# Gated cross-attention block in f32: bias products over ready sums, joined weight loads, shared centring, low halves of the last piece on VectorE, and a new order of calls

## The chip, the cores and the metric

The kernel runs on one core of one Trainium2 chip. The metric is the device time in microseconds of one execution. Three runs of the kernel before took 256.83, 257.38 and 257.5 us; the median is 257.38. All times in the profile come from one further execution, taken by the hardware profiler, which took 256.96 us.

Engines are named TensorE (PE in the rows, PEld for its weight loads), VectorE (DVE), ScalarE (ACT), GpSimd (POOL) and SyncE (SP, which here only issues DMAs).

## The reference

All of it is f32. x has 4 batches of 1024 rows of 256; the context has 4 batches of 154 rows of 256.

```python
q = layernorm(x) @ Wq.T + bq
k = ctx @ Wk.T + bk
v = ctx @ Wv.T + bv
scores = q @ k.T / 16              # 1024 x 154 per batch
scores = keep only the 32 largest of each row, others -inf
x = x + tanh(g_xattn) * ((softmax(scores) @ v) @ Wo.T + bo)
h = relu(layernorm(x) @ W1 + b1)   # 1024 wide
x = x + tanh(g_ffn) * (h @ W2 + b2)
```

## The kernel before

The 4096 rows of x are cut into 8 groups of 512 rows (four tiles of 128); a batch is two groups. Each group has two pieces p of two tiles for attention and for the FFN; the FFN pieces are numbered u = 0 to 15.

**Setup.** The query and key weights are folded into one matrix: fold_queries (L234) makes Wk' Wq in two row blocks m, with the key bias as one more column. Its rows are centred (centre_queries, L850: mean by bn_stats and bn_aggr, then a subtraction, all on VectorE), so that the layer norm of x needs only the row's reciprocal deviation later. make_keys(h, m) (L253) multiplies the folded matrix with the context, h = 0 for the first batch and h = 1 for the other three (462 columns). A part of the score that belongs to a context row alone is made by bias_scores(h) (L266): a column u (u_col) is widened to 128 equal columns on ScalarE (widen_u, L625), and two f32 products, one for each half of the 256 dimensions, sum u times context into all 128 rows. In the same way Wv and Wo are folded (fold_values, L276), and the value bias is made by widening bv (widen_bv, L631) and two products (fold_value_bias, L282). values_of(n) (L289) makes the values; the last 26 rows of the batches ("rests", n = 1 and n = 5) get the bias by one more f32 product with one partition (L311), which puts it in one extra row for each batch.

**Attention of a piece.** scores (L314, f32), then on VectorE scale_scores (L880), four rounds of max and match_replace (L897), and pick (L912), which multiplies the exponentials (exps on ScalarE, L686) with a mask of what was taken and sums them. ScalarE copies the last columns (copy_rest, L694), TensorE transposes the picks (L332), ScalarE rounds them to fp32r (pt_to_hi, L701), VectorE makes the low part (pt_to_lo, L922), TensorE multiplies with the values (attend, L351). VectorE adds x and makes statistics (residual, L928), GpSimd normalises (normalise_x2, L1167), TensorE transposes (transpose_x2n, L369), ScalarE and VectorE make high and low parts (x2nt_to_hi, x2nt_to_lo).

**FFN of a piece.** f32 products are made of three fp32r products (high by high, high by low, low by high). ffn_in(u, c) (L381) has six matmuls of 256 columns for one of eight blocks c; ScalarE applies relu twice (L712), once rounded; GpSimd makes the low part (hid_to_lo, L1189); ffn_out(u, c) (L414) has six matmuls that add into PSUM. In the last piece, last_ffn_out (L435) finishes tile by tile, and last_output (L961) stores each tile by itself.

Every engine runs its calls in the order in which the program lists them, and waits with semaphores. The lists of TensorE (L446 to L614), ScalarE (L720 to L835), VectorE (L973 to L1078) and GpSimd (L1196 to L1287) are written out by hand for groups 0 to 2, and a loop `for g in range(2, GROUPS - 1)` covers the other five rounds. SP issues all loads but the first batch's context (which ScalarE issues) from L190 on, in this order: wk, wq, first half of x_t of group 0, x of group 0, second half of x_t, value weights, small inputs, W1, the other context, x_t and x of group 1, W2.

Of the kernel before, what the change touches and what calls it, by code (L numbers as in the profile page):

```python
# [28 lines left out]
def gated_block(nc, x, x_t, w_k, w_q, ctx_t, w_vo, small, w1, w2, out):  # L29
# [4 lines left out]
    with stack:  # L34
# [9 lines left out]
        wk_in = sb("wk_in", [P, KD, D + 1])  # L44
        wq_in = sb("wq_in", [P, KD, D + 1])
# [5 lines left out]
        u_wide = sb("u_wide", [P, KD, P])  # L51
        bv_wide = sb("bv_wide", [P, KD, P])
# [78 lines left out]
        k_loaded, q_loaded, vo_loaded, small_loaded = sem("k_loaded"), sem("q_loaded"), sem("vo_loaded"), sem("small_loaded")  # L131
# [9 lines left out]
        u_wide_made, bv_wide_made = sem("u_wide_made"), sem("bv_wide_made")  # L141
        mt_ps_made, mt_step, u_made = sem("mt_ps_made"), sem("mt_step"), sem("u_made")
# [3 lines left out]
        sbias_ps_made, sbias_made = sem("sbias_ps_made"), sem("sbias_made")  # L146
        wvo_ps_made, wvo_made, bv_scaled, bo_scaled = sem("wvo_ps_made"), sem("wvo_made"), sem("bv_scaled"), sem("bo_scaled")
# [17 lines left out]
        last_y_made = sem("last_y_made")  # L165

# [3 lines left out]
        def _(sp):  # L170
# [19 lines left out]
            sp.dma_start(wk_in[:], w_k).then_inc(k_loaded, 16)  # L190
            sp.dma_start(wq_in[:], w_q).then_inc(q_loaded, 16)
            sp.dma_start(xt_in[0][:, :, 0:2 * P], x_t[0, :, :, 0:2 * P]).then_inc(first_xt_loaded, 16)
            load_x(0)
# [32 lines left out]
        def _(pe):  # L226
# [7 lines left out]
            def fold_queries(m):  # L234

                if m == 0:
                    pe.wait_ge(k_loaded, 16)
                    pe.wait_ge(q_loaded, 16)
# [14 lines left out]
            def make_keys(h, m):  # L253
                lo, hi = PIECES[h]
                if h == 0 and m == 0:
                    pe.wait_ge(mt_step, 3 * KD)
# [9 lines left out]
            def bias_scores(h):  # L266
                lo, hi = PIECES[h]
                if h == 0:
                    pe.wait_ge(u_wide_made, 1)
                else:  # L270
# [3 lines left out]
                last.then_inc(sbias_ps_made, 1)  # L274

            def fold_values(m):  # L276
                pe.wait_ge(vo_loaded, 16)
                for k in range(KD):
# [3 lines left out]
            def fold_value_bias():  # L282
                pe.wait_ge(bv_wide_made, 1)
                pe.wait_ge(key_bias_made, 1)
                for k in range(KD):
                    last = mm(y_ps[0][:, 0:D], bv_wide[:, k, :], wo_t[:, k, :], start=k == 0, stop=k == KD - 1)
                last.then_inc(wvo_ps_made, 1)

            def values_of(n):  # L289
# [16 lines left out]
                if is_rest:  # L306

                    if n == 1:
                        pe.wait_ge(rest_row_made, 2)
                        pe.wait_ge(vo_bias_made, 1)  # L310
                    last = mm(dst, rest_row[:], vo_bias[0:1, :], start=False, stop=True)  # L311
# [102 lines left out]
            def ffn_out(u, c):  # L414
# [14 lines left out]
                pe.wait_ge(hid_lo_made, KF * u + c + 1)  # L429
# [5 lines left out]
            def last_ffn_out():  # L435

                pe.wait_ge(hid_hi_made, KF * LAST + KF)
                for j in (2, 3):
                    for c in (KF - 2, KF - 1):
                        hid_hi_products(LAST, c, j)  # L440
                        if j == 2:
                            pe.wait_ge(hid_lo_made, KF * LAST + c + 1)
# [18 lines left out]
            make_keys(1, 0)  # L461
            make_keys(1, 1)
            attend(0, 0)
            scores(1, 0)
            values_of(2)
            bias_scores(1)
            values_of(3)
            transpose_x2n(0, 0)
            scores(1, 1)
# [5 lines left out]
            ffn_out(0, 0)  # L475
            ffn_in(0, 2)
            attend(0, 1)
            ffn_in(0, 3)
            ffn_in(0, 4)
            ffn_out(0, 1)  # L480
# [848 lines left out]
```

## Time and profile before

| | |
|---|---|
| runs | 256.83, 257.38, 257.5 us |
| profiled execution | 256.96 us, of which the span from first to last instruction is 255.1 us |
| TensorE busy | 249.6 us, 2018 matmuls |
| GpSimd busy | 177.6 us |
| VectorE busy | 170.7 us |
| ScalarE busy | 151.9 us |
| one subtraction of hid_to_lo on GpSimd | 0.746 us, 128 of them |
| one relu instruction on ScalarE | 0.475 us, 256 of them |

An f32 matmul stands in the trace as two instructions, so a call of two f32 products is a group of four ("x4"). Busy times of TensorE hold a modelled drain, so neighbouring matmuls overlap in the rows; the distance of two starts is what a matmul costs in a row of them. A row of the timeline gives the start, the duration, the instruction, and in brackets the idle time of its engine just before it and what ended that. A transfer has its issue in the timeline (SPq) and its time from issue to landing in the list of DMA issues.

### The profile page before, as it was taken

How to read it: one execution, taken by the hardware profiler on the slowest of the kernel's cores; microseconds unless marked ns; L12 is line 12 of the kernel's file. 1: busy time of each engine (PE TensorE's matmuls, PEld its weight loads, DVE VectorE, ACT ScalarE, POOL GpSimd, SP SyncE). 2: the span in 40 equal slices, each digit the busy share in tenths (PEclk: the TensorE clock that was granted, in tenths of full speed). 3: DMA queues.
4: the chain of work that ended last, by engine and by line, in shares of the span. 5: the costliest groups of instructions: out<-in, count | busy, mean ns of one | idle time of the engine just before them, and what ended most of it. 6: DMA issues, size and time to landing. Idle time of an engine off the chain costs nothing.

```text
span 255.1 us, 6002 instructions
## 1 busy us (share of the span) xinstructions
PE 249.6 (98%) x2018; PEld 243.1 (95%) x2018; DVE 170.7 (67%) x733; ACT 151.9 (60%) x385; POOL 177.6 (70%) x273
## 2 busy tenths in 40 slices
PE   7999999999999999999999999999999999999995
PEld 6877789999999999999999999999999999999994
DVE  1798899985997299498747887498748587511001
ACT  2476686656667374665746664566646575655561
POOL 3457799995998873679456982698556944696552
PEclk9999999999999999999999999999999999999999
DMA  7992204002500231001500070001100110002011
GB/s 204 401 418 109 82 1 122 12 3 82 167 0 4 76 131 44 1 4 58 189 3 0 3 242 10 0 3 41 44 3 0 44 41 4 0 0 86 0 44 41
DMA packets 7022, 17.30 MB, mean 68 GB/s; under 512 B 816, under 2 KB 2384, under 8 KB 6736
## 3 DMA queue, kind: packets, MB, share of 16 engines
q1 hardware_dynamic: 6720, 16.77, 18.5%
q8 instruction: 16, 0.26, 0.4%
q10 hardware_dynamic: 272, 0.16, 0.2%
q14 instruction: 14, 0.11, 0.1%
HBM read 12.44 MB, written 4.19 MB: 65 GB/s over the span
## 4 chain that ended last, share of the span: by engine, by line
PE 93%; DVE 2%; DMA 1%; ACT 1%; issue 1%; POOL 0%; POOLq 0%; SPq 0%; ACTq 0%; DVEq 0%
PE y_ps L412 12%; PE z_ps L397 12%; PE z_ps L395 11%; PE y_ps L407 11%; PE y_ps L408 11%; PE z_ps L396 11%; PE sc_ps L328 6%; PE pt_ps L347 3%; PE att_ps L366 2%; PE att_ps L365 1%; PE att_ps L363 1%; PE att_ps L364 1%; PE pt_ps L377 1%; DMA wq_in<-w_q 1%; PE att_ps L377 1%; PE z_ps L262 1%
## 5 line engine op out<-in xcount | busy, mean ns | idle before, releaser
L1193 POOL TENSOR_TENSOR hid_lo<-hid,hid_hi 128x256 fp32r<-128x256 f32 x128 | 93.2, 746 | 34.9 <-ACT hid L718 33.6
L717 ACT ACTIVATE hid_hi<-z_ps,small_in 128x256 fp32r<-128x256 f32 x128 | 60.8, 475 | 57.7 <-PE z_ps L397 56.8
L395 PE MATMUL z_ps<-x2nt_hi,w_hi 128*128 128x256 f32 x256 | 73.1, 285 | 0.0
L397 PE MATMUL z_ps<-x2nt_hi,w_lo 128*128 128x256 f32 x256 | 71.5, 279 | 0.0
L396 PE MATMUL z_ps<-x2nt_lo,w_hi 128*128 128x256 f32 x256 | 71.1, 278 | 0.0
L407 PE MATMUL y_ps<-w_hi,hid_hi 128*128 128x256 f32 x248 | 65.7, 287 | 0.0
L408 PE MATMUL y_ps<-w_lo,hid_hi 128*128 128x256 f32 x248 | 64.4, 281 | 0.0
L718 ACT ACTIVATE hid<-z_ps,small_in 128x256 f32<-128x256 f32 x128 | 60.8, 475 | 0.0
L412 PE MATMUL y_ps<-w_hi,hid_lo 128*128 128x256 f32 x248 | 50.4, 282 | 0.4 <-POOL hid_lo L1193 0.4
L395 PEld LDWEIGHTS z_ps<-x2nt_hi,w_hi 128*128 128x128 f32 x256 | 48.3, 189 | 0.2 <-issue 0.2
L396 PEld LDWEIGHTS z_ps<-x2nt_lo,w_hi 128*128 128x128 f32 x256 | 48.3, 189 | 0.0
L397 PEld LDWEIGHTS z_ps<-x2nt_hi,w_lo 128*128 128x128 f32 x256 | 48.1, 188 | 0.0
L407 PEld LDWEIGHTS y_ps<-w_hi,hid_hi 128*128 128x128 f32 x248 | 46.7, 188 | 0.4 <-issue 0.3
L408 PEld LDWEIGHTS y_ps<-w_lo,hid_hi 128*128 128x128 f32 x248 | 46.7, 188 | 0.0
L412 PEld LDWEIGHTS y_ps<-w_hi,hid_lo 128*128 128x128 f32 x248 | 38.3, 188 | 0.6 <-POOL hid_lo L1193 0.6
L909 DVE MATCH_REPLACE8 left<-top,left 128x154 f32<-128x154 f32 x96 | 28.3, 302 | 0.0
L905 DVE MAX8 top<-left 128x8 f32<-128x154 f32 x96 | 25.5, 306 | 0.2
L937 DVE SCALAR_TENSOR_TENSOR x<-att_ps,inv_denom,x_ring 128x256 f32<-128x256 f32 x32 | 14.0, 479 | 16.0 <-PE att_ps L366 15.8
L1187 POOL TENSOR_TENSOR x<-x,b_pair 128x512 f32<-128x512 f32 x16 | 20.6, 1299 | 0.1
L328 PE MATMUL sc_ps<-keys,xt_in 128*128 128x154 f32 x128 | 19.4, 295 | 0.0
L1170 POOL TENSOR_SCALAR norm<-mv 128x2 f32<-128x2 f32 x16 | 3.1, 193 | 23.3 <-DVE mv L946 23.1
L924 DVE TENSOR_TENSOR pt_lo<-pt_ps,pt_hi 128x256 fp32r<-128x256 f32 x16 | 6.8, 423 | 18.3 <-ACT pt_hi L705 18.2
(132 smaller groups left out, 408.4 us busy)
## 6 DMA issues: line engine op xcount, KB each, us to landing
x_ring<-x SPq DMA_DIRECT2D x8, 512.0 KB, 5.1
out<-x SPq DMA_DIRECT2D x15, 256.0 KB, 3.1
xt_in<-x_t SPq DMA_DIRECT2D x7, 512.0 KB, 3.6
w_in<-w SPq DMA_DIRECT2D x2, 1024.0 KB, 10.5
wvo_in<-w_vo SPq DMA_DIRECT2D x1, 513.0 KB, 6.7
xt_in<-x_t SPq DMA_DIRECT2D x2, 256.0 KB, 5.7
ctx_in<-ctx_t SPq DMA_DIRECT2D x1, 462.0 KB, 9.1
stacked<-values SPq DMA_DIRECT2D x9, 32.0 KB, 2.4
```

Of the source, the lines that this page charges most:

```text
L328: last = mm(sc_ps[p][:, t * S:(t + 1) * S], xt_in[n % 2][:, k, rows], keys[:, k, at:at + S], start=k == 0, stop=k == KD - 1)
L395: mm(dst, w1_hi[:, k, cols], hi[:, k, toks], start=k == 0, stop=False)
L396: mm(dst, w1_hi[:, k, cols], lo[:, k, toks], start=False, stop=False)
L397: last = mm(dst, w1_lo[:, k, cols], hi[:, k, toks], start=False, stop=k == KD - 1)
L407: mm(ffn_sum(u, j), hid_hi[:, c % RING, rows], w2_hi[:, c, :], start=opens, stop=False, skip_group_check=True)
L408: mm(ffn_sum(u, j), hid_hi[:, c % RING, rows], w2_lo[:, c, :], start=False, stop=False, skip_group_check=True)
L412: return mm(ffn_sum(u, j), hid_lo[:, c % RING, rows], w2_hi[:, c, :], start=False, stop=c == KF - 1, skip_group_check=True)
L717: func(hid_hi[:, c % RING, :], z_ps[c % 2][:, 0:2 * P], ACT.Relu, bias=b1[:, c:c + 1]).then_inc(hid_hi_made, 1)
L718: func(hid[:, c % RING, :], z_ps[c % 2][:, 0:2 * P], ACT.Relu, bias=b1[:, c:c + 1]).then_inc(hid_made, 1)
L905: nc.vector.max(top[:, j, 8 * r:8 * r + 8], score[:, j, :] if r == 0 else left[:, j, :]).then_inc(topk_step, 1)
L909: nc.vector.match_replace(left[:, j, :], top[:, j, 8 * r:8 * r + 8], score[:, j, :] if r == 0 else left[:, j, :], TAKEN).then_inc(topk_ste ...
L1193: nc.gpsimd.tensor_tensor(hid_lo[:, slot, :], hid[:, slot, :], hid_hi[:, slot, :], ALU.subtract).then_inc(hid_lo_made, 1)
```

## The change

1. **Score bias.** widen_u goes. ScalarE multiplies the context's first half of the dimensions with u (weigh_ctx); for the first batch VectorE multiplies the second half and adds (add_first_ctx), for the others ScalarE multiplies it too and GpSimd adds (add_other_ctx). One product with ones then sums over the partitions.
2. **Value bias.** widen_bv goes. ScalarE weighs both halves of Wo by bv (weigh_wo), GpSimd adds them (add_wo), and one product with ones remains. The finished bias is split into a high part (ScalarE, value_bias_to_hi) and a low part (GpSimd, value_bias_to_lo), and the rests get it by two fp32r products in place of one f32 product.
3. **Weights joined.** wk and wq come in one DMA; the load of x of group 0 goes ahead of both halves of x_t.
4. **Centring shared.** For row block 0 VectorE makes only the negated mean, ScalarE subtracts it and copies u.
5. **normalise_second.** One of the two tiles of normalise_x2(0, 0) goes from GpSimd to VectorE.
6. **Last low halves.** The eight hid_to_lo of the last piece go from GpSimd to VectorE (last_hid_to_lo).
7. **Order.** The lists of all four engines are rearranged, in the part written out by hand and in the loop.

The new functions and the changed order near the start (the order of later calls is cut):

```diff
+            sp.dma_start(wkq_in[:], w_kq).then_inc(kq_loaded, 16)
+            load_x(0)
             sp.dma_start(xt_in[0][:, :, 0:2 * P], x_t[0, :, :, 0:2 * P]).then_inc(first_xt_loaded, 16)
-            load_x(0)
...
 def bias_scores(h):
+    pe.wait_ge(ctx_u_added[h], 1)
-    for k in range(KD):
-        last = mm(y_ps[1][:, 0:hi - lo], u_wide[:, k, :], ctx_in[:, k, lo:hi], start=k == 0, stop=k == KD - 1)
+    mm(y_ps[1][:, 0:hi - lo], ones[:], ctx_u[:, 1, lo:hi], start=True, stop=True).then_inc(sbias_ps_made, 1)
...
 def fold_value_bias():
+    mm(y_ps[0][:, 0:D], ones[:], wo_bv[:, 1, :], start=True, stop=True).then_inc(value_bias_ps_made, 1)
...
-    last = mm(dst, rest_row[:], vo_bias[0:1, :], start=False, stop=True)
+    mm(dst, ones_row[:], vo_bias_hi[0:1, :], start=False, stop=False)
+    last = mm(dst, ones_row[:], vo_bias_lo[0:1, :], start=False, stop=True)
...
 # TensorE's list
             make_keys(0, 1)
+            fold_values(0)
             bias_scores(0)
             scores(0, 0)
-            fold_values(0)
             scores(0, 1)
             fold_values(1)
             fold_value_bias()
+            scores(1, 0)
             values_of(0)
             values_of(1)
...
 # ScalarE
+def centre_first_queries():
+    act.wait_ge(mt_step, 3)
+    func(mt[:, 0, :], z_ps[0][:, 0:D], ACT.Identity, bias=neg_mean[:]).then_inc(first_mt_made, 1)
+    func(u_col[:, 0:1], z_ps[0][:, D:D + 1], ACT.Copy).then_inc(u_made[0], 1)
+def weigh_wo():
+    act.wait_ge(vo_loaded, 16)
+    for k in range(KD):
+        func(wo_bv[:, k, :], wo_t[:, k, :], ACT.Identity, scale=bv[:, k, :]).then_inc(wo_bv_made, 1)
...
 # ScalarE's list
             make_neg_half()
+            centre_first_queries()
             copy_key_bias()
-            widen_u()
+            weigh_ctx(0)
+            weigh_wo()
             copy_keys(0, 0)
             copy_keys(0, 1)
+            take_tanh()
             copy_score_bias(0)
-            take_tanh()
-            widen_bv()
+            w1_to_hi(0)
             exps(0, 0)
             fold_wvo()
-            w1_to_hi(0)
             scale_bv()
+            weigh_ctx(1)
+            value_bias_to_hi()
             copy_values(0)
...
 # VectorE
+def normalise_second():
+    dve.wait_ge(norm2_step, 3)
+    nc.vector.tensor_scalar(x2n[:, 1, :], x2[0][:, 1, :], norm2[:, 1, 1:2], norm2[:, 2, 1:2], ALU.add, ALU.mult).then_inc(x2n_made, 1)
+def last_hid_to_lo(c):
+    dve.wait_ge(hid_hi_made, KF * LAST + c + 1)
+    dve.wait_ge(hid_made, KF * LAST + c + 1)
+    nc.vector.tensor_tensor(hid_lo[:, c, :], hid[:, c, :], hid_hi[:, c, :], ALU.subtract).then_inc(last_lo_made, 1)
...
 # GpSimd's list
             w1_to_lo(1)
             w2_to_lo(0)
+            w2_to_lo(1)
             hid_to_lo(0, 0)
-            w2_to_lo(1)
...
 # TensorE's loop, calls between the two transposes of picks
             transpose_picked(a, 0)
-            ffn_out(u, 2)
-            ffn_out(u, 3)
             ffn_in(u, 6)
             ffn_in(u, 7)
             ffn_out(u, 4)
-            if has_n:
-                scores(n, 0)
+            ffn_out(u, 5)
             attend(a, 0)
             ffn_in(u + 1, 0)
-            ffn_in(u + 1, 1)
-            ffn_out(u, 5)
             ffn_out(u, 6)
             transpose_picked(a, 1)
```

## Rows read from the trace of the kernel before

**Rows 1.** The page, part 1: busy us (share of the span) x instructions.
```profile
PE 249.6 (98%) x2018; PEld 243.1 (95%) x2018; DVE 170.7 (67%) x733; ACT 151.9 (60%) x385; POOL 177.6 (70%) x273
```
**Rows 2.** Stages: from:to, length, busy us (instructions) by engine, clock, DMA.
```profile
24.00:34.00 10.00, 9.83 (x56) 7.42 (x55) 8.65 (x37) 7.12 (x19) 7.81 (x10) 1.00 0.16 53
...
42.00:239.00 197.00, 197.00 (x1678) 197.00 (x1677) 136.65 (x581) 120.30 (x310) 142.91 (x214) 1.00 0.13 42
```
**Rows 3.** Waits of TensorE: us in total, times, longest us.
```profile
PE z_ps L311 <- POOL vo_bias L1112: 0.4, 1, 0.4
```
**Rows 4.** Timeline of the centring: start us, us, instruction [idle before <-releaser].
```profile
6.93 0.48 DVE L857 TENSOR_SCALAR mt<-z_ps,mt_mean 128x256 f32<-128x256 f32 x1
...
7.40 0.42 DVE L853 BATCH_NORM_STATS2 mt_stats<-z_ps 128x6 f32<-128x256 f32 x1
...
8.61 0.79 PE L262 MATMUL pt_ps<-ctx_in,mt 128*128 128x154 f32 x4 [0.30 <-DVE mt L857]
```
**Rows 5.** Timeline of the picks and what stood beside them.
```profile
16.40 0.30 DVE L917 SCALAR_TENSOR_TENSOR picked<-left,probs 128x154 f32<-128x154 f32 x1
...
16.64 0.83 DVE L917 SCALAR_TENSOR_TENSOR picked<-left,probs 128x154 f32<-128x154 f32 x1
...
22.78 0.88 DVE L937 SCALAR_TENSOR_TENSOR x<-att_ps,inv_denom,x_ring 128x256 f32<-128x256 f32 x2 [0.83 <-PE att_ps L366]
...
25.86 1.10 POOL L1179 TENSOR_SCALAR x2n<-x,norm 128x256 f32<-128x256 f32 x2
...
28.34 0.69 DVE L951 TENSOR_TENSOR x2nt_lo<-pt_ps,x2nt_hi 128x512 fp32r<-128x512 f32 x1 [0.79 <-ACT x2nt_hi L709]
...
29.23 1.38 POOL L1144 TENSOR_TENSOR w_lo<-w_in,w_hi 128x512 fp32r<-128x512 f32 x1
...
29.39 1.39 DVE L917 SCALAR_TENSOR_TENSOR picked<-left,probs 128x154 f32<-128x154 f32 x1
...
31.17 0.66 PE L347 MATMUL pt_ps<-ident,picked 128*128 128x128 f32 x4 [0.17 <-ACT picked L699]
```
**Rows 6.** Timeline of the end.
```profile
250.45 0.73 POOL L1193 TENSOR_TENSOR hid_lo<-hid,hid_hi 128x256 fp32r<-128x256 f32 x1 [0.66 <-ACT hid L718]
...
251.23 0.39 PE L412 MATMUL y_ps<-w_hi,hid_lo 128*128 128x256 f32 x1 [0.37 <-POOL hid_lo L1193]
```
**Rows 7.** The chain of waits in order of time: start us, us, what.
```profile
11.72 0.86 PE z_ps L279 x4
...
14.53 0.47 ACT wvo L660
...
24.65 1.55 PE y_ps L273 x4
...
32.70 0.62 PE y_ps L311 x2
...
33.99 0.23 PE y_ps L412 x2
```
**Rows 8.** Issues in the timeline, and issue to landing (KB, us).
```profile
3.60 0.60 SPq L195 DMA_DIRECT2D wvo_in<-w_vo  x1
...
6.13 0.64 SPq L174 DMA_DIRECT2D xt_in<-x_t  x1
...
wvo_in<-w_vo SPq DMA_DIRECT2D x1, 513.0 KB, 6.7
...
DMA to landing us min/median/max: 9.8/9.8/9.8
```
**Rows 9.** Timeline around the first scores.
```profile
10.40 1.31 PE L328 MATMUL sc_ps<-keys,xt_in 128*128 128x154 f32 x8
...
11.07 0.68 ACT L634 ACTIVATE bv_wide<-ones,wvo_in 128x128 f32<-128x128 f32 x2
...
11.76 0.66 DVE L894 SCALAR_TENSOR_TENSOR score<-sc_ps,norm,score_bias 128x154 f32<-128x154 f32 x2 [1.41 <-PE sc_ps L328]
```
**Rows 10.** Groups of VectorE by shape: busy us, mean ns of one, idle before.
```profile
L924 DVE TENSOR_TENSOR pt_lo<-pt_ps,pt_hi 128x256 fp32r<-128x256 f32 x16 | 6.8, 423 | 18.3 <-ACT pt_hi L705 18.2
```

More of the change, by code:

```diff
@@ L26, with gated_block @@
 LAST = len(PARTS) - 1
-def gated_block(nc, x, x_t, w_k, w_q, ctx_t, w_vo, small, w1, w2, out):
+def gated_block(nc, x, x_t, w_kq, ctx_t, w_vo, small, w1, w2, out):
     f32, f32r = mybir.dt.float32, mybir.dt.float32r
@@ L282, in fold_value_bias @@
             def fold_value_bias():
-                pe.wait_ge(bv_wide_made, 1)
+                pe.wait_ge(wo_bv_added, 1)
                 pe.wait_ge(key_bias_made, 1)
-                for k in range(KD):
-                    last = mm(y_ps[0][:, 0:D], bv_wide[:, k, :], wo_t[:, k, :], start=k == 0, stop=k == KD - 1)
-                last.then_inc(wvo_ps_made, 1)
+                mm(y_ps[0][:, 0:D], ones[:], wo_bv[:, 1, :], start=True, stop=True).then_inc(value_bias_ps_made, 1)
             def values_of(n):
@@ L483, in _ @@
             ffn_out(0, 3)
-            ffn_out(0, 4)
             ffn_in(0, 6)
             ffn_in(0, 7)
+            ffn_out(0, 4)
             transpose_picked(1, 0)
             transpose_x2n(0, 1)
-            scores(2, 0)
             ffn_out(0, 5)
             ffn_out(0, 6)
+            scores(2, 0)
             ffn_in(1, 0)
+            attend(1, 0)
             ffn_in(1, 1)
-            attend(1, 0)
+            ffn_out(0, 7)
             ffn_in(1, 2)
             ffn_in(1, 3)
-            ffn_out(0, 7)
@@ L498, in _ @@
             ffn_out(1, 0)
+            ffn_out(1, 1)
             ffn_in(1, 4)
             ffn_in(1, 5)
-            ffn_out(1, 1)
             ffn_out(1, 2)
             ffn_in(1, 6)
+            transpose_x2n(1, 0)
             ffn_in(1, 7)
-            transpose_x2n(1, 0)
+            scores(2, 1)
             ffn_out(1, 3)
             ffn_out(1, 4)
-            scores(2, 1)
             transpose_picked(1, 1)
             ffn_in(2, 0)
+            ffn_out(1, 5)
             ffn_in(2, 1)
-            ffn_out(1, 5)
+            attend(1, 1)
@@ L783, in _ @@
             relu(2, 5)
+            exps(2, 1)
+            pt_to_hi(2, 0)
+            x2nt_to_hi(1, 1)
             relu(2, 6)
-            x2nt_to_hi(1, 1)
-            exps(2, 1)
             relu(2, 7)
@@ L1020, in _ @@
             pt_to_lo(1, 1)
+            output(0, 0)
             topk_round(2, 0, 3)
@@ L1075, in _ @@
             output(GROUPS - 2, 1)
+            last_hid_to_lo(0)
+            last_hid_to_lo(1)
+            last_hid_to_lo(2)
             output(GROUPS - 1, 0)
+            for c in range(3, KF):
+                last_hid_to_lo(c)
             last_output(0)
@@ L1176, in normalise_x2 @@
                     pool.wait_ge(x2nt_ps_made, 2 * (a - 1) + p + 1)
-                for t in range(2):
+                for t in range(1 if a == 0 and p == 0 else 2):
                     j = 2 * p + t
@@ L1282, in _ @@
                 add_b2(a, 1)
-                if n + 1 < GROUPS:
-                    rstd_x(n + 1)
-            for u in (LAST - 1, LAST):
-                for c in range(KF):
-                    hid_to_lo(u, c)
+            for c in range(KF):
+                hid_to_lo(LAST - 1, c)
 def kernel(x, ctx_1024, g_xattn, g_ffn, L0_xattn_Wq, L0_xattn_bq, L0_xattn_Wk, L0_xattn_bk, L0_xattn_Wv, L0_xattn_bv,
```

307 lines of the change are left out of this document (176 added, 131 removed).

## The prediction

> **What bounds the kernel now.** I read the page first, then the stages (busy time by window), the waits, the chain of waits, and last the timeline of the first 34 us and of the end. TensorE is busy for 98% of the span [rows 1]. By stage it is tighter still: from 42 to 239 us it has no gap at all, 1678 matmuls in 197.00 us or 0.117 us each, while VectorE, ScalarE and GpSimd are busy for 61 to 73% of that stretch; from 24 to 34 us it is idle for 0.17 us [rows 2]. So a call that is rearranged after 42 us has nothing to win there: it can only keep the gapless row or break it. What can be won is TensorE work that goes, waits before 34 us, and the end.
>
> The waits before 34 us are few. The longest behind an engine is L311's for the value bias from GpSimd, 0.4 us [rows 3]. The first keys wait 0.30 us for VectorE's centring [rows 4]. The transposes of the second picks (L347 at 31.17) wait 0.17 us for ScalarE's copy [rows 5], which follows VectorE's pick: at that point the top-k chain on VectorE, not TensorE, sets the pace. At the end TensorE stands 0.37 us before one of the last products, for GpSimd's subtraction [rows 6].
>
> The sum is made against the profiled execution: 256.96 us, a span of 255.1 and 1.9 around it. It lies 0.42 below the median of 257.38.
>
> **TensorE work that goes.** Score bias of the other batches: two f32 products of 462 columns take 1.55 us [rows 7], one takes 0.78: -0.78. Score bias of the first batch: the same with 154 columns, a third of it: -0.26. Value bias: two f32 products of 256 columns take 0.86 (the shape of L279) [rows 7], one remains: -0.43. The two rests: an f32 product with one partition takes 0.62; two fp32r products take its place, at 0.23 the pair as in L412 [rows 7]. L412 has 128 partitions, and no row shows fp32r with one; in f32 the product with one (0.62) took more than half of L279's 0.86, so of the bounds 0.23 and 0.62 I take 0.35: -0.27 each. Together -2.0 us, if TensorE's waits stay as they are.
>
> **Centring shared.** VectorE's first subtraction (0.48 at 6.93) becomes a negation of one column, and ScalarE, idle then, subtracts. The negation lies between 0 and 0.48; I take 0.12, for one column of 256. So the second statistics start 0.36 earlier than 7.40, and the first keys near 8.25 instead of 8.61 [rows 4].
>
> **Loads.** The joined weights save SP one issue, of some 0.60 us at this length [rows 8], less what the longer row adds; the transfers queue behind one another, so later landings move by 0 to 0.4, and I take 0.2. The load of x passes the first half of x_t; both stand ahead of the value weights on the queue before and after, so both are in by 10.3 and not needed sooner (next part).
>
> **What the new ScalarE order costs.** Here the gain goes. weigh_wo waits for the value weights, and it now stands ahead of both key copies; tanh, score bias and exps are queued behind these. The weights were issued at 3.60 and landed 6.7 us later, at 10.30 [rows 8]; I take 10.1. Two scalings of 128x256: two of 128x128 took 0.68 [rows 9], two of L660's form would be 0.94 [rows 7]; I take 0.85. With 0.7 for the two key copies (the same 0.68) the keys are whole at 11.65, so scores(0, 0) starts near 11.7 instead of 10.40 [rows 9]: +1.3. The 0.36 of the centring and the 0.26 of the bias are swallowed by this wait; fold_values(0), moved up, fills part of it once the weights are there. VectorE's first score step starts at 13.05 instead of 11.76 [rows 9].
>
> scores(1, 0), now ahead of the values, adds a second wait: x_t of group 1 was issued at 6.13 and landed 9.8 us later, at 15.9 [rows 8], and TensorE would be there by about 15.2 (11.7, two scores of at most 1.31, 0.86 and 0.43). The values stand behind it, but the transposes after them need the first pick, which ended 5.7 us after VectorE's first score step (16.64 + 0.83 - 11.76) and so ends near 18.8: the wait is covered. So is the longer way of the value bias, a ScalarE rounding and a second GpSimd pass more (below 0.47 and about 0.73 by [rows 7] and [rows 6]). Without that cover it is up to 1.3 us.
>
> **From there VectorE carries the time to the second picks.** From its first score step (11.76) to the transposes (31.17) the kernel before takes 19.4 us. In it are 0.83 of waiting for attention products, 0.79 for ScalarE's x2nt_hi, and picks that ran long: 0.83 and 1.39 where a free one takes 0.30, together 1.6 too much [rows 5]. In the kernel after VectorE is the late one, so of the 1.62 of waiting I keep 0.45 and 0.25. The added normalise_second costs 0.15 to 0.55 (the latter half of L1179's 1.10 [rows 5]); I take 0.25. Picks: as before. So 19.4 - 0.9 + 0.25 = 18.75, and the transposes come at 13.05 + 18.75 = 31.8, 0.6 later. After them only the second rest is shorter (-0.27). At the first ffn_out, where the gapless row begins, the kernel after stands 0.3 us behind: the 2.0 us of removed work have turned into waits.
>
> **The rest.** Between 34 and 42 us normalise_x2(0, 1) on GpSimd now comes behind a third w2 subtraction that waits for a later rounding on ScalarE: 0 to 0.5 us of stall, I take 0.1. The loop I take as gapless. The end: VectorE's subtraction of a 128x256 tile takes 0.42 [rows 10] in place of 0.73 [rows 6]: -0.31, which leaves 0.06 of the wait. The output of the last group's first half now stands behind three of these, some 2 us later, still about 8 us ahead of the end.
>
> Sum: 256.96 + 0.3 + 0.1 - 0.31 = 257.05. Landings up to 0.4 earlier would pull every step from the key copies on with them, and I lean to that side: the forecast is **256.7 us**.
>
> **Rivals.**
>
> 1. *The work that goes is kept as gain.* If the value weights are in by about 9.3, ScalarE is not held, the keys are ready under fold_values(0), and VectorE starts no later than before: 256.96 - 2.0 - 0.36 - 0.31 = 254.3. For it: where an engine is never idle, removed work counts in full [rows 1, 2]. Against it: of a landing at 10.30, 1.0 us would have to go. Half of that gives some 255.5.
>
> 2. *Slower: the second picks are held twice.* The pick at 29.39 took 1.39 us and ended with GpSimd's subtraction of w2 that began at 29.23 and took 1.38 [rows 5]. So a pick waits for a GpSimd operation that has begun. In the kernel before, GpSimd next had hid_to_lo, and waited for ScalarE; in the kernel after a second 128x512 subtraction (w2_to_lo(1)) stands directly behind the first, so both picks can be caught, one by each. It decides from the point where the first of these picks starts after w1_to_lo(1) has ended. Price 1.4 more: 258.1.
>
> The Trainium skill, "SBUF — State Buffer", section "Who interferes with whom", has this as a rule: a VectorE instruction with two SBUF inputs and a GpSimd instruction that reads SBUF exclude each other for a whole instruction, and issue order decides who waits. The trace agrees: 29.39 + 1.39 = 30.78 against 29.23 + 1.38 = 30.61. By the same section normalise_second, a tensor_scalar, may exclude GpSimd's other half instead of running beside it, which no row here shows.
>
> 3. *The loop stalls each round.* Between the two transposes of picks of a group stood nine FFN calls of six matmuls, scores and attend: 62 matmuls' worth of 0.117 and the scores, some 8.3 us; now there are six calls and attend, some 5.1. If a held pick (0.5) uses up that cover, 0.3 us in each of five rounds: 258.2. Against it: the removed cover is work that VectorE did not need in the rows, since TensorE had no gap.
>
> **How the numbers follow.** What a measurement can tell from no change is about 0.3%, 0.77 us, so faster is below 256.6 and slower above 258.15 by the median. The forecast, 256.1 to 257.5, has 0.48: 0.12 of it falls below 256.6, 0.36 within. Rival 1 has 0.24, all faster. Rival 2 has 0.20: 0.17 slower (with the stall between 34 and 42 us on top), 0.03 within. Rival 3 has 0.08: 0.07 slower, 0.01 within. Faster 0.36, same 0.40, slower 0.24. The range leaves out the best of rival 1 and the worst of rivals 2 and 3: 254.5 to 258.6.
>
> **What would show it.** Right: ScalarE's first copy of keys follows the weights' landing, near 10.95; scores(0, 0) near 11.7; VectorE's first score step near 13; the transposes of the second picks at 31.3 to 32.3 with a wait for ScalarE's copy; no gap from 45 us on; at most 0.2 us of wait at the last products. Wrong: key copies at 9.5 to 10 (rival 1), a second pick that ends after 32.4 with w2_to_lo(1) (rival 2), waits that return every 28 us (rival 3). If the one-partition fp32r pair takes 0.6 us, the rests give nothing.

## The result and the profile after

The kernel after takes 256.50 us (median of 9 runs, 256.21 to 256.74), beside 257.09 for 9 runs of the kernel before: a ratio of 0.9976, with a 95% interval of 0.9966 to 0.9986. That is a gain of 0.6 us, or 0.24%. The interval does not reach 1, so the gain is real, but it is under the 0.3% that the prediction takes for the least difference that counts. The profiled execution took 256.42 us instead of 256.96, its span 254.6 instead of 255.1.

The forecast was 256.7, so the size is right. The way to it is not: in the profiled executions the kernel after is 0.8 us ahead at the first ffn_out, where the prediction had it 0.3 behind, and then gives 0.7 of that back in three waits. What remains is mostly the end.

Part 1 of the page after, and the stages (columns as in [rows 2]):

```profile
PE 249.3 (98%) x2012; PEld 242.4 (95%) x2012; DVE 175.9 (69%) x743; ACT 155.1 (61%) x389; POOL 174.0 (68%) x267
...
42.00:75.00 33.00, 32.77 (x276) 32.36 (x276) 29.73 (x129) 22.02 (x58) 28.46 (x39) 1.00 0.18 58
75.00:239.00 164.00, 164.00 (x1400) 164.00 (x1399) 107.92 (x452) 100.07 (x252) 114.52 (x175) 1.00 0.12 40
```

TensorE has six matmuls less and is as full as before [rows 1]. From 75 to 239 us there is no gap, so the new order of the loop costs nothing. The gap is in the part written out by hand, before 75 us; in [rows 2] there was none.

**Up to 33 us.** Timeline of the kernel after, in the order of the chain:

```profile
4.18 2.96 PE L248 MATMUL z_ps<-wkq_in 128*128 128x257 f32 x8
7.18 0.43 DVE L881 BATCH_NORM_STATS2 mt_stats<-z_ps 128x6 f32<-128x256 f32 x1
9.49 0.91 ACT L655 ACTIVATE wo_bv<-wvo_in 128x256 f32<-128x256 f32 x2 [0.45 <-DMA wvo_in<-w_vo]
10.31 0.37 ACT L669 ACTIVATE keys<-pt_ps,key_bias 128x154 f32<-128x154 f32 x1
11.01 2.36 PE L337 MATMUL sc_ps<-keys,xt_in 128*128 128x154 f32 x16
12.36 0.66 DVE L939 SCALAR_TENSOR_TENSOR score<-sc_ps,norm,score_bias 128x154 f32<-128x154 f32 x2 [1.88 <-PE sc_ps L337]
15.16 1.31 PE L337 MATMUL sc_ps<-keys,xt_in 128*128 128x154 f32 x8 [0.50 <-DMA xt_in<-x_t]
18.13 0.38 PE L319 MATMUL z_ps<-vo_bias_hi,ones_row 1*128 1x256 f32 x1
18.14 0.29 ACT L723 ACTIVATE picked<-picked 128x108 f32<-128x108 f32 x1
18.57 0.64 PE L356 MATMUL pt_ps<-ident,picked 128*128 128x128 f32 x4
22.53 0.88 DVE L982 SCALAR_TENSOR_TENSOR x<-att_ps,inv_denom,x_ring 128x256 f32<-128x256 f32 x2
25.60 0.41 DVE L902 TENSOR_SCALAR x2n<-x,norm 128x256 f32<-128x256 f32 x1 [0.32 <-POOL norm L1246]
25.68 0.68 POOL L1252 TENSOR_SCALAR x2n<-x,norm 128x256 f32<-128x256 f32 x1
26.42 0.66 PE L386 MATMUL pt_ps<-ident,x2n 128*128 128x128 f32 x4 [0.46 <-POOL x2n L1252]
28.56 0.31 DVE L962 SCALAR_TENSOR_TENSOR picked<-left,probs 128x154 f32<-128x154 f32 x1
28.65 2.70 POOL L1217 TENSOR_TENSOR w_lo<-w_in,w_hi 128x512 fp32r<-128x512 f32 x2
28.80 1.41 DVE L962 SCALAR_TENSOR_TENSOR picked<-left,probs 128x154 f32<-128x154 f32 x1
30.59 0.66 PE L356 MATMUL pt_ps<-ident,picked 128*128 128x128 f32 x4 [0.18 <-ACT picked L723]
32.47 0.39 PE L416 MATMUL y_ps<-w_hi,hid_hi 128*128 128x256 f32 x1
```

The key copies do wait for the value weights, as predicted, and the first scores come 0.6 us later than in [rows 9]. The transposes of the first picks start at 18.57 (18.03 before), those of the second at 30.59 (31.17, [rows 5]), the first ffn_out at 32.47 (33.25 before). So 0.54 us is lost up to the first picks, 1.12 is won between the first and the second, and 0.20 from there to the first ffn_out. The 0.54 holds for these two executions only: in before_tail, which has the code of the kernel before in this part, the first picks' transposes start at 18.54 (last section).

At 18.57 two chains arrive together. TensorE's own list runs without a gap from its wait for x_t at 15.16, and ScalarE's copy of the picks ends at 18.43. So a faster VectorE wins nothing here (keys_first), and a later one costs at once (values_late).

**After 33 us.** The three waits of TensorE, with what held it:

```profile
41.85 0.42 PEld L386 LDWEIGHTS att_ps<-ident,x2n 128*128 128x128 f32 x4 [0.24 <-POOL x2n L1252]
...
44.22 0.69 DVE L996 TENSOR_TENSOR x2nt_lo<-att_ps,x2nt_hi 128x512 fp32r<-128x512 f32 x1
44.97 0.19 PEld L404 LDWEIGHTS z_ps<-x2nt_hi,w_hi 128*128 128x128 f32 x1 [0.22 <-DVE x2nt_lo L996]
...
70.88 1.50 POOL L1266 TENSOR_TENSOR hid_lo<-hid,hid_hi 128x256 fp32r<-128x256 f32 x2 [0.40 <-ACT hid L742]
71.07 0.72 DVE L962 SCALAR_TENSOR_TENSOR picked<-left,probs 128x154 f32<-128x154 f32 x1
71.72 0.84 DVE L962 SCALAR_TENSOR_TENSOR picked<-left,probs 128x154 f32<-128x154 f32 x1
72.95 0.42 PEld L356 LDWEIGHTS pt_ps<-ident,picked 128*128 128x128 f32 x4 [0.42 <-ACT picked L723]
...
250.32 0.43 DVE L1020 TENSOR_TENSOR hid_lo<-hid,hid_hi 128x256 fp32r<-128x256 f32 x1 [0.97 <-ACT hid L742]
250.80 0.39 PE L421 MATMUL y_ps<-w_hi,hid_lo 128*128 128x256 f32 x1
```

GpSimd's normalising ends late (0.24); VectorE makes x2nt_lo behind a pt_lo that nobody needs so soon (0.22); and two picks of (2, 1) are held by two hid_to_lo (0.42). These are idle times of the weight loads. From start to start, the products on the two sides of these places stand 0.27, 0.28 and 0.50 us apart, where the mean of the row is 0.117 (first paragraph of the prediction): 0.70 us too much. In the last piece the same product starts at 249.90 (249.99 before): of the 0.78, 0.09 is left. The same 1845 products lie between the first ffn_out and this one, and take 216.74 us in the kernel before and 217.43 in the kernel after, 0.69 more, which is the size of the three waits. At the end the product that started at 251.23 [rows 6] starts at 250.80, since VectorE's subtraction takes 0.43 instead of 0.73.

### The profile page after: what moved, and what is told of

It is laid out like the page before. It is cut to its first block, busy times and chain, and to the rows that moved or that the text cites. A ratio compares the mean times of both kernels' runs of the same rounds, so it can differ in the third digit from the quotient of the medians.

```text
span 254.6 us, 6000 instructions
## 1 busy us (share of the span) xinstructions
PE 249.3 (98%) x2012; PEld 242.4 (95%) x2012; DVE 175.9 (69%) x743; ACT 155.1 (61%) x389; POOL 174.0 (68%) x267
## 4 chain that ended last, share of the span: by engine, by line
PE 85%; DMA 3%; POOL 3%; DVE 3%; ACT 3%; SPq 1%; issue 1%; DVEq 0%
PE y_ps L421 11%; PE y_ps L417 11%; PE y_ps L416 11%; PE z_ps L404 11%; PE z_ps L406 11%; PE z_ps L405 11%; PE sc_ps L337 5%; DMA w_in<-w 3%; PE pt_ps L356 3%; PE att_ps L375 1%; PE att_ps L374 1%; PE att_ps L372 1%; PE att_ps L373 1%; PE att_ps L386 1%; PE pt_ps L386 1%; DVE picked L962 1%
## 5 line engine op out<-in xcount | busy, mean ns | idle before, releaser
L1266 POOL TENSOR_TENSOR hid_lo<-hid,hid_hi 128x256 fp32r<-128x256 f32 x120 | 87.7, 744 | 45.8 <-ACT hid L742 45.4
L742 ACT ACTIVATE hid<-z_ps,small_in 128x256 f32<-128x256 f32 x128 | 60.1, 470 | 0.0
L996 DVE TENSOR_TENSOR x2nt_lo<-att_ps,x2nt_hi 128x512 fp32r<-128x512 f32 x8 | 5.5, 691 | 22.8 <-ACT x2nt_hi L733 22.7
L337 PEld LDWEIGHTS sc_ps<-keys,xt_in 128*128 128x128 f32 x128 | 17.5, 190 | 1.6 <-DMA xt_in<-x_t 0.9
L1252 POOL TENSOR_SCALAR x2n<-x,norm 128x256 f32<-128x256 f32 x31 | 17.1, 559 | 1.8
```

The costliest lines, as they stand in the source:

```text
L337: last = mm(sc_ps[p][:, t * S:(t + 1) * S], xt_in[n % 2][:, k, rows], keys[:, k, at:at + S], start=k == 0, stop=k == KD - 1)
L742: func(hid[:, c % RING, :], z_ps[c % 2][:, 0:2 * P], ACT.Relu, bias=b1[:, c:c + 1]).then_inc(hid_made, 1)
L1266: nc.gpsimd.tensor_tensor(hid_lo[:, slot, :], hid[:, slot, :], hid_hi[:, slot, :], ALU.subtract).then_inc(hid_lo_made, 1)
```

## Experiments

The time is each kernel's median; the ratio is to runs of the kernel before on the same chip, with its 95% interval. The kernel after has 0.9976.

| kernel | us | ratio | interval |
|---|---|---|---|
| keys_first | 256.38 | 0.9977 | 0.9968 to 0.9986 |
| twice_biases | 257.16 | 1.0000 | 0.9987 to 1.0013 |
| two_mended | 255.67 | 0.9943 | 0.9931 to 0.9956 |
| warm_6 | 256.51 | 0.9972 | 0.9960 to 0.9985 |
| all_mended | 255.58 | 0.9946 | 0.9929 to 0.9963 |
| pool_norm | 256.70 | 0.9982 | 0.9968 to 0.9996 |
| before_tail | 256.78 | 0.9988 | 0.9976 to 1.0001 |
| pick_late | 257.68 | 1.0023 | 1.0013 to 1.0033 |
| attend_late | 257.07 | 1.0004 | 0.9993 to 1.0015 |
| values_late | 256.99 | 1.0001 | 0.9992 to 1.0011 |
| bias_behind | 255.85 | 0.9954 | 0.9938 to 0.9971 |
| picks_free | 255.51 | 0.9937 | 0.9921 to 0.9952 |

The traces say more than the times. Start of the transposes of the first picks and of the second picks, and the way between them:

| kernel | first | second | between |
|---|---|---|---|
| before | 18.03 | 31.17 | 13.14 |
| after | 18.57 | 30.59 | 12.02 |
| before_tail | 18.54 | 31.68 | 13.14 |
| keys_first | 18.60 | 30.65 | 12.05 |
| values_late | 19.16 | 31.17 | 12.01 |
| warm_6 | 18.38 | 30.39 | 12.01 |
| two_mended | 18.71 | 30.72 | 12.01 |
| all_mended | 18.38 | 30.41 | 12.03 |
| bias_behind | 18.86 | 30.81 | 11.95 |
| picks_free | 19.11 | 30.75 | 11.64 |
| twice_biases | 18.58 | 31.32 | 12.74 |
| attend_late | 18.41 | 31.16 | 12.75 |
| pool_norm | 18.56 | 30.98 | 12.42 |
| pick_late | 18.72 | 31.96 | 13.24 |

The way is 12.01 to 12.05 whenever the same work stands in it, whatever comes ahead. The first column is not so steady: kernels with the same code on all engines up to there have 18.41 (attend_late) to 18.72 (pick_late), so a shift of 0.3 us in it shows nothing. Two parts of the change, undone one at a time, lengthen the way: the place of the attention by 0.73 (attend_late), GpSimd's second half by 0.40 (pool_norm). Their sum, 1.13, is all of the 1.12 by which the change shortened it. No run undoes both, and none puts scores(1, 0) back into this stretch, which the change moved out of it.

**values_late**

```diff
-            sp.dma_start(wvo_in[:], w_vo).then_inc(vo_loaded, 16)
             sp.dma_start(small_in[:], small).then_inc(small_loaded, 16)
+            sp.dma_start(wvo_in[:], w_vo).then_inc(vo_loaded, 16)
```

> The kernel after with the load of the small constants (261 KB) issued ahead of the value weights instead of behind them, so that these land 0.6 to 0.9 us later, near the 10.1 to 10.3 of the prediction. Theory: with that landing the steps of the prediction up to the first score step come out as it had them (keys whole near 11.6, scores(0, 0) near 11.7, VectorE's first score step near 13.0); VectorE's first pick then ends behind TensorE's rests, 0.4 to 0.6 us later than the 18.57 of the transposes now, and all that follows comes later by that: 256.9 to 257.1. Rival: there is cover for it (TensorE waits 0.50 us for x_t of group 1 at 15.16 anyway), the transposes move by less than 0.2 us, and the time stays within 0.2 of 256.5.

```profile
10.11 0.91 ACT L655 ACTIVATE wo_bv<-wvo_in 128x256 f32<-128x256 f32 x2 [0.68 <-DMA wvo_in<-w_vo]
11.62 2.36 PE L337 MATMUL sc_ps<-keys,xt_in 128*128 128x154 f32 x16
12.97 0.66 DVE L939 SCALAR_TENSOR_TENSOR score<-sc_ps,norm,score_bias 128x154 f32<-128x154 f32 x2 [2.11 <-PE sc_ps L337]
18.65 0.35 PE L319 MATMUL z_ps<-vo_bias_hi,ones_row 1*128 1x256 f32 x1 [0.51 <-POOL vo_bias_lo L1180]
18.72 0.29 ACT L723 ACTIVATE picked<-picked 128x108 f32<-128x108 f32 x1 [0.56 <-DVE picked L962]
```

With a landing at 10.11 the first steps of the prediction come out to a tenth (11.7 and 13.05 were predicted), and the time goes up by 0.5 us. Two things pass the delay on, equally late. TensorE now waits 0.51 us for the value bias, and ScalarE's copy of the first picks ends at 19.01 where it ended at 18.43. The transposes start 0.15 behind this copy, and 0.14 in the kernel after, so this run does not tell which of the two holds them.

**keys_first**

```diff
 # TensorE
-            fold_values(0)
             bias_scores(0)
             scores(0, 0)
+            fold_values(0)
 # ScalarE
-            weigh_wo()
             copy_keys(0, 0)
             copy_keys(0, 1)
-            take_tanh()
             copy_score_bias(0)
+            weigh_wo()
+            take_tanh()
```

> The kernel after, with two moves of the change undone: on ScalarE both key copies and the score bias stand ahead of weigh_wo again, on TensorE the score bias and scores(0, 0) stand ahead of fold_values(0) again. Theory: the key copies wait for the value weights (9.49 in the kernel after), and VectorE carries the delay to the second picks. Then scores(0, 0) starts near 10.3 instead of 11.01, VectorE's first score step near 11.65 instead of 12.36, and the transposes of the second picks come earlier by as much of the 0.7 us as TensorE waits for ahead of them, 0.3 to 0.6 us; so does the time: 255.9 to 256.2. Rival: the wait is hidden, since scores(1, 0) waits for x_t of group 1 at 15.2 in either order; then the transposes move by under 0.1 us and the time stays at 256.5.

```profile
10.39 1.31 PE L337 MATMUL sc_ps<-keys,xt_in 128*128 128x154 f32 x8
...
17.68 0.29 ACT L723 ACTIVATE picked<-picked 128x108 f32<-128x108 f32 x1
18.20 0.35 PE L319 MATMUL z_ps<-vo_bias_hi,ones_row 1*128 1x256 f32 x1 [0.30 <-POOL vo_bias_lo L1180]
18.60 0.66 PE L356 MATMUL pt_ps<-ident,picked 128*128 128x128 f32 x4
```

The rival holds, by another cover than it named. The scores come 0.62 us earlier, VectorE's first score step too (11.75), and the copy of the picks ends 0.46 earlier (17.97), but TensorE then stands before the value bias, which comes as late as ever. VectorE's half microsecond is worth nothing.

**twice_biases**

```diff
+    mm(y_ps[1][:, 0:hi - lo], ones[:], ctx_u[:, 1, lo:hi], start=True, stop=True)
     mm(y_ps[1][:, 0:hi - lo], ones[:], ctx_u[:, 1, lo:hi], start=True, stop=True).then_inc(sbias_ps_made, 1)
...
+    mm(y_ps[0][:, 0:D], ones[:], wo_bv[:, 1, :], start=True, stop=True)
     mm(y_ps[0][:, 0:D], ones[:], wo_bv[:, 1, :], start=True, stop=True).then_inc(value_bias_ps_made, 1)
```

> The kernel after, with each of the three bias products (score bias of the first batch, of the others, value bias) done twice, so that TensorE's removed work is back: 0.26 + 0.78 + 0.43 us by the rows of before. The result is the same. Theory: up to 31 us VectorE's chain to the second picks sets the end, so removed TensorE work is worth little; the transposes of the second picks move from 30.59 by 0.2 us or less for the 0.78 and 0.43 that stand behind the first score step (the 0.26 ahead of it delays that by up to 0.26): together 0.2 to 0.5 us, time 256.7 to 257.0. Rival: TensorE is the bound there, and the whole 1.47 us comes back: 258.0.

```profile
4.14 1.90 PE L248 MATMUL z_ps<-wkq_in 128*128 128x257 f32 x8
9.54 1.13 PE L290 MATMUL z_ps<-wvo_in 128*128 128x256 f32 x4 [0.90 <-DMA wvo_in<-w_vo]
...
23.32 0.88 DVE L984 SCALAR_TENSOR_TENSOR x<-att_ps,inv_denom,x_ring 128x256 f32<-128x256 f32 x2 [0.84 <-PE att_ps L377]
```

Between the two expectations: 0.7 us comes back, not 0.2 to 0.5 and not 1.47. The trace says which part. The first transposes start at 18.58 as in the kernel after, so the doubled first score bias and value bias, 0.69 by the prediction's terms, cost nothing: the one is covered by the wait for the keys (scores(0, 0) at 11.03, and at 11.01 in the kernel after), the other by the wait for x_t, across which two starts of TensorE now lie 0.44 apart where they lay 0.88 apart. The doubled score bias of the other batches (0.78) stands ahead of the attention, VectorE's residual waits 0.84 for it, and the way between the picks is 0.72 longer. In this run the folded weights also took 1.90 us instead of 2.96 and nothing came of it: TensorE then waited 0.90 for the value weights.

**attend_late**

```diff
             make_keys(1, 0)
-            bias_scores(1)
-            attend(0, 0)
             make_keys(1, 1)
+            attend(0, 0)
+            bias_scores(1)
```

> The kernel after with one rearranged place put back: TensorE makes the second keys of the other batches ahead of attend(0, 0), and their score bias behind it, as before the change. Theory: the attention products of the first group stand on the chain to the second picks (attention, residual, normalised rows, their transposes, scores and picks), and what TensorE does between the transposes of the first picks (18.57) and them counts in full; removed score bias behind them is worth nothing. The place gets one product of 1.55 us in place of one of 0.78 ahead of the attention: 0.77 later, the transposes of the second picks at 31.3, time 257.2. Rival: VectorE's top-k chain sets the pace, as the prediction had it; then the attention can be 0.77 later without harm, and the time stays at 256.5.

```profile
23.16 0.88 DVE L982 SCALAR_TENSOR_TENSOR x<-att_ps,inv_denom,x_ring 128x256 f32<-128x256 f32 x2 [0.84 <-PE att_ps L375]
...
26.98 0.66 PE L386 MATMUL pt_ps<-ident,x2n 128*128 128x128 f32 x4 [1.18 <-POOL x2n L1252]
```

As the theory had it: 0.73 longer between the picks, 0.6 us more in time, and the kernel is level with the one before. The residual waits for the attention, then TensorE waits 1.18 for the rows that come of it. The score bias stands behind the attention here, as in the kernel before, and ahead of that wait of 1.18: its second product of 0.78 would have gone into the wait. So its removal alone would have been worth nothing there; the gain came from moving the attention ahead of the second call for the keys.

**pool_norm**

```diff
-            normalise_second()
...
-            for t in range(1 if a == 0 and p == 0 else 2):
+            for t in range(2):
```

> The kernel after without normalise_second: GpSimd normalises both halves of the first rows again, as before the change. Theory, from the kernel after: the transposes of x2n waited 0.46 us for GpSimd, so a half on VectorE (0.41) beside GpSimd's was a gain; with both on GpSimd (1.10 instead of 0.68) these transposes come at 26.8, w1_to_lo(1) and the w2 subtractions 0.4 later, and VectorE, 0.4 earlier, is held in its first pick until w1_to_lo(1) ends (29.1) and in the second until the first w2 subtraction ends (30.5): the transposes of the second picks at 31.0 to 31.2 instead of 30.59, the time 256.9 to 257.1. Rival, from the prediction: normalise_second costs VectorE's chain 0.25 us; without it the second picks come 0.25 earlier, and the time is 256.3.

```profile
26.82 0.66 PE L386 MATMUL pt_ps<-ident,x2n 128*128 128x128 f32 x4 [0.90 <-POOL x2n L1251]
28.75 0.52 DVE L962 SCALAR_TENSOR_TENSOR picked<-left,probs 128x154 f32<-128x154 f32 x1
29.04 2.68 POOL L1216 TENSOR_TENSOR w_lo<-w_in,w_hi 128x512 fp32r<-128x512 f32 x2
29.20 1.39 DVE L962 SCALAR_TENSOR_TENSOR picked<-left,probs 128x154 f32<-128x154 f32 x1
```

The theory holds in the trace (30.98 for 31.0 to 31.2; both picks held). The time rose by 0.2 us where 0.4 to 0.6 was expected; its interval and that of the kernel after overlap.

**pick_late**

```diff
             x2nt_to_lo(0, 0)
+            nc.vector.bn_stats(mt_stats[:, 0, :], x_ring[:, 0, 0:D])
             pick(0, 1)
```

> The kernel after, with one operation more on VectorE (statistics of 256 columns, whose result nobody uses, about 0.37 us) ahead of the second picks, so that the first of them starts after GpSimd's first w2 subtraction instead of 0.09 ahead of it. This tests rival 2 of the prediction. Theory: an operation of these picks that starts after a GpSimd subtraction has begun is held to its end; the first pick ends at 30.0 with the first subtraction, the second is then caught by the second one and ends at 31.4, and the transposes come near 31.7 instead of 30.6: 1.1 us later, time 257.5. Rival: when the first subtraction ends, the waiting VectorE is served ahead of GpSimd's next one; then the second pick takes 0.3, the transposes come near 30.8, and the time is 256.7.

```profile
28.80 2.59 POOL L1218 TENSOR_TENSOR w_lo<-w_in,w_hi 128x512 fp32r<-128x512 f32 x2
29.04 1.22 DVE L962 SCALAR_TENSOR_TENSOR picked<-left,probs 128x154 f32<-128x154 f32 x1
30.20 1.37 DVE L962 SCALAR_TENSOR_TENSOR picked<-left,probs 128x154 f32<-128x154 f32 x1
31.96 0.66 PE L356 MATMUL pt_ps<-ident,picked 128*128 128x128 f32 x4 [1.36 <-ACT picked L723]
```

Both picks are caught, one by each subtraction; the transposes come 1.37 us later and the time rises by 1.2. The kernel after escaped this by 0.09 us: its first pick started at 28.56, the subtraction at 28.65. The margin is not the chance of one execution: it is 0.08 or 0.09 in two_mended, all_mended and bias_behind too, and both engines start from the same GpSimd operation (L1246), which releases VectorE at 25.60 and GpSimd's own half at 25.68.

**two_mended**

```diff
 # VectorE
-            pt_to_lo(1, 0)
             x2nt_to_lo(0, 1)
+            pt_to_lo(1, 0)
 # TensorE
-            transpose_picked(2, 1)
             ffn_in(3, 1)
+            transpose_picked(2, 1)
```

> The kernel after, with two calls moved: VectorE makes x2nt_lo(0, 1) ahead of pt_lo(1, 0), and TensorE transposes the picks (2, 1) behind ffn_in(3, 1) instead of ahead of it. Theory: what the kernel after had won by 32.5 us (0.78) is given back in three waits of TensorE: at 41.85 for GpSimd's normalise (0.24), at 44.97 for VectorE's x2nt_lo (0.22), at 72.95 for ScalarE's copy of picks that GpSimd held (0.42). The two moves take away the last two, and in a stretch without other gaps that counts in full: 0.6 us, time 255.9. Rival: the waits only move (to attend(1, 0) for pt_lo, and to the next call that needs what the picks delayed), and the time stays at 256.4 to 256.5.

```profile
42.00:75.00 33.00, 33.00 (x280) 32.94 (x281) 30.29 (x129) 22.80 (x60) 29.06 (x40) 1.00 0.19 58
```

The stage has no gap any more, four matmuls more fit into it, and the time falls by 0.8 us (0.6 was expected). The 1845 products from the first ffn_out on take 216.73 us, as in the kernel before: the two moves win 0.70. The picks of (2, 1) are still held, 0.72 and 0.84 us; one FFN call between them and their transposes hides it. This kernel beats both the kernel before and the kernel after.

**before_tail**

```diff
+            last_hid_to_lo(0)
+            last_hid_to_lo(1)
+            last_hid_to_lo(2)
             output(GROUPS - 1, 0)
+            for c in range(3, KF):
+                last_hid_to_lo(c)
```

> The kernel before, with one part of the change alone: the last part's low halves of the hidden rows are made by VectorE instead of GpSimd. Theory: the last subtraction takes 0.42 instead of 0.73, TensorE's wait at the end falls from 0.37 to 0.1 or less, and the time by 0.3 us, to 256.7 of 257.0. Rival: VectorE's outputs stand ahead of or behind these subtractions and delay them or the store; the time doesn't move.

GpSimd's eight calls for the last part go, as in the change.
The distance from the product ahead of the wait to the one behind it fell from 0.65 to 0.31 us. The time fell by 0.1, with an interval that holds both 0.3 and nothing. The term is shown in the trace, not in the time. In its profiled execution all steps from the first keys to the first ffn_out came 0.5 later than in that of the kernel before, by code that the two share (last section).

**all_mended**: keys_first and two_mended together, and

```diff
             add_wo()
-            scale_b2()
...
             hid_to_lo(0, 1)
+            scale_b2()
             w2_to_lo(2)
```

> The kernel after with the two moves of two_mended, the two of keys_first, and GpSimd's scale_b2 moved from ahead of the value bias into an idle place (ahead of w2_to_lo(2), where GpSimd waited 1.56 us). In keys_first the scores came 0.62 us earlier, and TensorE then waited 0.30 us for vo_bias_lo at 18.20: GpSimd reached vo_bias late, since the scaling of b2 (0.94) and others stood ahead of it. Theory: the value bias was what kept the 0.62 from being passed on; with it earlier, the transposes of the first picks start at 18.0 to 18.1 instead of 18.60, the attention product and the second picks come 0.3 to 0.5 us earlier, and the time is 255.2 to 255.4 (two_mended has 255.67). Rival: GpSimd, busy without a pause from 15.8 to 31.3, sets the pace to the normalised rows at 26.4; they don't move, and the time stays at 255.6 to 255.7.

The first transposes start at 18.38 and the second at 30.41, 0.2 earlier than in the kernel after, which is within the spread between executions; not at 18.0 to 18.1. The wait for the value bias is gone, but in this run the folded weights took 3.27 us, and from 10.5 to 18.4 TensorE has hardly a gap. In time it can't be told from two_mended.

**bias_behind**: all_mended with the attention ahead of the score bias.

```diff
             make_keys(1, 0)
-            bias_scores(1)
             attend(0, 0)
+            bias_scores(1)
```

> The kernel all_mended with the score bias of the other batches behind attend(0, 0) instead of ahead of it (keys, attention, bias, keys). Theory: the attention products can then start up to 0.78 us earlier, but VectorE's low half of the probabilities ends only at 20.6 and its residual stands behind a score step and a top-k round that end where the residual starts now; so the gain is 0.1 us or less, and the time 255.5 to 255.6. Rival: TensorE alone holds that place, and 0.4 us or more are won: 255.2.

No gain was seen in the time, but the comparison is spoiled: the second group's x_t landed late, and TensorE waited 1.21 us for it at 15.46. The way between the two transposes is 11.95, and 12.03 in all_mended. That is the 0.1 us or less of the theory and not the rival's 0.4, from one trace.

**picks_free**: all_mended with a wait.

```diff
             w1_to_lo(1)
+            pool.wait_ge(picked_made, 4)
             w2_to_lo(0)
```

> The kernel all_mended with one wait more: GpSimd starts its first w2 subtraction only when both second picks are made. Theory: GpSimd held the second of them (1.42 us in place of 0.3); set free, the picks end near 29.0 instead of 29.95, but TensorE has ffn_in(0, 1) to do until 30.2, so the transposes come at 30.24 instead of 30.41: 0.2 us won, time 255.4; the subtractions, half a microsecond later, are still in time for the first ffn_out (32.2) and for the low halves behind them. Rival: GpSimd's half microsecond is missing later, at the normalised rows near 41 us, where TensorE already waits 0.2 us for it, and the time is 255.6 or more.

```profile
29.29 0.31 DVE L962 SCALAR_TENSOR_TENSOR picked<-left,probs 128x154 f32<-128x154 f32 x1
29.74 2.52 POOL L1217 TENSOR_TENSOR w_lo<-w_in,w_hi 128x512 fp32r<-128x512 f32 x2 [0.56 <-issue]
```

A pick that GpSimd can't catch takes 0.31 us instead of 1.42, and the way between the transposes falls from 12.03 to 11.64, by 0.39 where 0.2 was expected. The time is the lowest of all, 0.6% under the kernel before, though not apart from two_mended and all_mended. In its profiled run x_t landed late and TensorE waited 1.60 us for it until 15.71, so that the first transposes start 0.73 later than in all_mended and the first ffn_out 0.29 later.

**warm_6**

```diff
-WARM_UPS = 7
+WARM_UPS = 6
```

> The kernel after, with six products ahead of the first weights instead of seven. In the kernel before TensorE stood idle from 4.19 to 4.84 and the key products went at 0.22 us a pass from the second on; in the kernel after it went on at 4.18 without a pause, and four passes took 0.43 each. Theory: the higher rate comes at a certain time after TensorE's start or later, whatever the pause, and more work before it doesn't help: the second statistics start at 7.18 as now, time 256.5. Rival: the pause of 0.4 us brings the rate back as in before, the key products take 2.2 us instead of 2.8, and VectorE's statistics start 0.5 us earlier; since the value weights then hold the keys, the time gains 0.2 us at most.

The second statistics started at 6.88 instead of 7.18, the time is that of the kernel after. This settles nothing on the pause, since the same eight passes vary by more between runs that share this code (last section).

## Why the prediction was right, and where it was not

- **Landing of the value weights: mis-sized.** The issue moved up by 0.57 (from 3.60 to 3.03) and the transfer took 6.5 instead of 6.7. The prediction took 0.2 of "0 to 0.4"; it was 0.8. With the landing that it had assumed, values_late reaches its first two steps and is 0.5 us slower than the kernel after.
- **"From there VectorE carries the time to the second picks": failed.** keys_first has VectorE 0.6 us earlier and gains nothing. At the first transposes VectorE's picks and TensorE's own list arrive together; behind them the chain ran by attention, residual and normalising (attend_late, pool_norm), to picks that GpSimd holds (picks_free). The value bias, which the prediction held to be covered, just was: GpSimd had it at 17.92, TensorE took it at 18.13. With the scores 0.6 earlier TensorE waited 0.30 for it, with the value weights 0.6 later 0.51.
- **The removed TensorE work turned into waits: half right.** Of what twice_biases put back, the two products ahead of the first transposes (0.69) were worth nothing, the third (0.78) counted nearly in full, since it stood ahead of the attention. The pair of one-partition fp32r products takes 0.44 (18.13 to 18.57), not 0.35, where [rows 7] has 0.62 for one in f32. Behind the second picks, where the prediction counted 0.27 for the second rest, 0.20 was won.
- **normalise_second: wrong in sign.** Not 0.25 on VectorE's chain, but 0.40 won, because the transposes waited for GpSimd's half. VectorE waited 0.32 before it, so it had the time.
- **Centring.** The second statistics started at 7.18 (7.04 predicted), the first keys at 8.45 (8.25). Nothing hung on it.
- **34 to 42 us and the loop.** The loop is gapless, as predicted. For the normalising 0.1 was predicted, and a wait of 0.24 came; the waits for x2nt_lo and at 72.95 were not foreseen. The last has the mechanism of rival 3 (a held pick whose cover was moved), but once, in the part written by hand, not in each round.
- **The end: right.** -0.31 predicted, -0.33 in the trace.
- **Rival 1** asked for a landing by 9.3; it came at 9.5. Even so its premise is refuted: an earlier start of the scores (keys_first) was not kept as gain, and 0.69 us of work put back ahead of the first transposes (twice_biases) cost nothing. **Rival 2** did not come, by 0.09 us; pick_late shows its mechanism, and 1.37 us where 1.4 was priced.

The sum behind the forecast was 257.05, from which 0.35 was taken off for earlier landings. That step was right in kind: the landing came 0.6 earlier than assumed, which by values_late is worth 0.5. That the sum itself meets the 256.99 of values_late is luck, since two errors of opposite sign cancel in it: the first ffn_out stands there at 33.05, 0.5 ahead of the 33.55 that the prediction comes to, and behind it the same products take 0.64 us more than in the kernel before, where the prediction had 0.1.

## What to carry to other kernels

Ask of each removed operation what stands behind it in its engine's list: the same 0.78 us counted nearly in full ahead of the attention (0.72), and behind it would have gone into a wait of 1.18. When calls are rearranged in a part without gaps, look at each call's last producer, and leave one call of other work between a product that may be held and its consumer; the two moves of two_mended (0.8 us) were worth more than the whole change (0.6). Where two GpSimd subtractions stand back to back, look at the start of a VectorE operation such as the pick: 0.48 us later (pick_late) cost 1.37, and the margin was 0.09.

## What the hardware showed

The eight passes of fold_queries took 1.90, 2.24, 2.96 and 3.27 us in four of the profiled runs, three of which share the code up to there. Single passes started 0.43 or 0.22 us apart. In twice_biases all of them, from 4.14 on, went at the faster pace; in all_mended the step from the one to the other came at 6.9 us. The granted clock is 1.00 in all of these stretches, but the two paces differ by nearly the factor of 2.4 to 1.2 GHz, so that it was the clock is argued and not shown. What the engine did before differed only in the kernel before, where it stood idle for 0.45 us ahead of the first pass. The Trainium skill, "TensorE: Matmul & The Clock Gate", section "What's actually happening", has the point of the rise vary by 500 ns to either side from run to run. That it varies agrees with the trace; the spread here is larger, 2.6 us or more, if the clock is the cause. So with the order of the kernel after the first keys come anywhere from 7.4 to 8.9 us. There that is covered by the wait for the value weights: attend_late has the first keys at 7.41 and pool_norm at 8.87, and their first picks' transposes start at 18.41 and 18.56.

In the kernel before nothing covers it. before_tail shares its code up to the last piece; the passes took 2.84 us in its profiled run beside 2.24, and the first keys, scores, picks and the first ffn_out all came 0.5 later. The change may also have taken this spread out of the time: the 9 runs of the kernel after lie within 0.53 us, those of the kernel before within 0.86. How much of the gain of 0.6 is due to that was not tested.

normalise_second ran beside GpSimd's half (25.60 to 26.01 and 25.68 to 26.36): GpSimd took 0.68 us where its mean is 0.56, so the two did not exclude each other for a whole instruction, as the prediction had thought possible.
